# LSTM scan on one core: the closing product of each gate group streams 8 columns in place of 32

### What does this kernel compute?

```python
# x (8, 256, 256), h0 = cond (8, 256), Wx and Wh (256, 1024), b (1024,), weight (256, 256), all float32
xW = einsum('ntd,dk->ntk', x, Wx) + b
def step(carry, xw_t):                  # 256 steps, one after the other
    a = xw_t + prev_h @ Wh
    i, f, o = sigmoid(a[:, :H]), sigmoid(a[:, H:2*H]), sigmoid(a[:, 2*H:3*H])
    g = tanh(a[:, 3*H:])
    next_c = f * prev_c + i * g
    next_h = o * tanh(next_c)
x = x + hs                              # hs: next_h of all steps
ys = cond / sqrt(256)
d = rsqrt(einsum('bi,io->bo', ys * ys, weight * weight) + 1e-8)
out = x + einsum('bsi,io->bso', x * ys[:, None, :], weight) * d[:, None, :]
```

### What was edited?

A new helper, `last_product`, multiplies the same weights with the 8 columns of the step alone and adds into the 8 columns of the step alone. It stands in place of `lo(gate, h, 1)` for all four gates and both halves, 8 times a step. For O, the order of the six products is another too: `lo` of `k` = 0 moves behind the `hi` and `low_weight` products of `k` = 1.

```diff
+                def last_product(gate, h):
+                    to, cols, _ = gate_at(q, h, gate)
+                    return nc.tensor.matmul(to[:, s, :], wh_hi[:, 1, cols], H_lo[1][:, s % WIN, s % WIN],
+                                            start=False, stop=True, skip_group_check=True)
...
-                lo(F, 0, 1)
-                lo(F, 1, 1).then_inc(f_summed, 1)
+                last_product(F, 0)
+                last_product(F, 1).then_inc(f_summed, 1)
...
-                lo(G, 0, 1)
-                lo(I, 0, 1).then_inc(ig_summed[0], 1)
+                last_product(G, 0)
+                last_product(I, 0).then_inc(ig_summed[0], 1)
...
-                lo(G, 1, 1)
-                lo(I, 1, 1).then_inc(ig_summed[1], 1)
+                last_product(G, 1)
+                last_product(I, 1).then_inc(ig_summed[1], 1)
...
                     for k in range(KC):
                         hi(O, h, k)
                         low_weight(O, h, k)
-                        ins = lo(O, h, k)
-                    ins.then_inc(o_summed[h], 1)
+                    lo(O, h, 0)
+                    last_product(O, h).then_inc(o_summed[h], 1)
```

### Where does the old version spend its time?

How to read it: one execution, slowest core, us unless ns; L and a number is a source line. 1 busy time by engine, 2 the same in 40 slices (tenths; PEclk the granted TensorE clock), 3 DMA queues, 4 the chain that set the end, 5 groups by cost and what they waited for, 6 DMA issues and landing times.

```text
span 499.3 us, 31104 instructions
## 1 busy us (share of the span) xinstructions
PE 474.2 (95%) x13134; PEld 427.6 (86%) x13145; DVE 352.2 (71%) x2481; ACT 267.6 (54%) x1869; POOL 7.3 (1%) x19
## 2 busy tenths in 40 slices
PE   8999999999999999999999999999999999999886
PEld 5888988889888898988889898898988889888774
DVE  6577677676677767677776777767677776777775
ACT  3556555555645655555555554555555565555553
POOL 5000000000000000000000000000000000000000
PEclk9899999999999999999999999999999999999999
DMA  6000000000000000010000000000000000000000
GB/s 222 14 4 3 5 26 3 5 26 3 26 4 14 15 5 24 4 26 3 5 26 5 24 5 17 12 5 26 3 25 5 3 25 5 13 5 14 3 5 24
DMA packets 5660, 8.57 MB, mean 17 GB/s; under 512 B 624, under 2 KB 5008, under 8 KB 5520
## 3 DMA queue, kind: packets, MB, share of 16 engines
q1 hardware_dynamic: 5360, 6.44, 4.5%
q10 hardware_dynamic: 160, 0.14, 0.1%
HBM read 4.48 MB, written 2.10 MB: 13 GB/s over the span
## 4 chain that ended last, share of the span: by engine, by line
PE 73%; ACT 17%; DVE 7%; issue 3%; DVEq 0%
PE ig_ps L762 34%; PE fo_ps L762 26%; ACT scan_in L312 6%; DVE H_hi L458 6%; ACT so L316 6%; PE fo_ps L681 5%; ACT tc L320 4%; PE side_ps L696 3%; PE ig_ps L681 2%; PE side_ps L700 1%; PE side_ps L661 1%; PE side_ps L851 1%; DVE chunk_max L404 0%; PE ig_ps L690 0%; PE ig_ps L844 0%
## 5 line engine op out<-in xcount | busy, mean ns | idle before, releaser
L762 PE MATMUL ig_ps<-H_hi,wh_lo 128*128 128x32 f16 x2550 | 243.5, 176 | 0.0
L762 PE MATMUL ig_ps<-H_hi,wh_hi 128*128 128x32 f16 x2550 | 243.3, 176 | 0.0
L762 PE MATMUL fo_ps<-H_hi,wh_hi 128*128 128x32 f16 x1530 | 180.0, 181 | 18.4 <-DVE H_hi L458 3.8
L762 PE MATMUL ig_ps<-H_lo,wh_hi 128*128 128x32 f16 x2550 | 192.2, 176 | 0.0
L762 PE MATMUL fo_ps<-H_hi,wh_lo 128*128 128x32 f16 x1530 | 173.0, 176 | 0.0
L762 PEld LDWEIGHTS fo_ps<-H_hi,wh_hi 128*128 128x128 f16 x1530 | 115.1, 96 | 61.1 <-DVE H_hi L458 52.5
L762 PEld LDWEIGHTS ig_ps<-H_hi,wh_hi 128*128 128x128 f16 x2550 | 161.6, 96 | 0.0
L762 PEld LDWEIGHTS ig_ps<-H_hi,wh_lo 128*128 128x128 f16 x2550 | 161.6, 96 | 0.0
L308 ACT ACTIVATE forget<-fo_ps 128x16 f32<-128x16 f32 x255 | 47.0, 184 | 189.3 <-PE fo_ps L762 189.3
L762 PE MATMUL fo_ps<-H_lo,wh_hi 128*128 128x32 f16 x1530 | 145.4, 178 | 0.0
L762 PEld LDWEIGHTS ig_ps<-H_lo,wh_hi 128*128 128x128 f16 x2550 | 130.8, 96 | 0.0
(11 more groups left out here) (115 smaller groups left out, 369.0 us busy)
## 6 DMA issues: line engine op xcount, KB each, us to landing
out_dram<-o_sb SPq DMA_DIRECT2D x16, 128.0 KB, 2.3
x_in<-in_x_dram SPq DMA_DIRECT2D x15, 128.0 KB, 2.9
wh_sb<-in_L_cond_Wh_dram SPq DMA_DIRECT2D x2, 512.0 KB, 4.4
wx_sb<-in_L_cond_Wx_dram SPq DMA_DIRECT2D x2, 512.0 KB, 6.7
w_sb<-in_L_cond_weight_dram SPq DMA_DIRECT2D x1, 256.0 KB, 7.3
x_in<-in_x_dram ACTq DMA_DIRECT2D x1, 128.0 KB, 5.2
bias_rows<-in_L_cond_b_dram SPq DMA_DIRECT2D x3, 4.0 KB
cond_sb<-in_cond_dram ACTq DMA_DIRECT2D x1, 8.0 KB
```

The costliest lines, as they stand in the source:

```text
L762: return nc.tensor.matmul(to[:, window, :], w[:, k, cols], part[k][:, s % WIN], start=False, stop=True, skip_group_check=True)
```

### How fast was the old version?

| what | value |
|---|---|
| median of three executions | 500.79 us |
| profiled execution | 501.1 us, span 499.3 us |
| TensorE matmul (PE) | 474.2 us busy, 95% |
| TensorE weight load (PEld) | 427.6 us, 86% |
| VectorE (DVE) / ScalarE (ACT) | 352.2 us, 71% / 267.6 us, 54% |
| chain that ended last | PE 73%, ACT 17%, DVE 7%, issue 3% |
| granted TensorE clock, mean of the run | 0.997 |
| the same from 20 to 25 us, PE matmuls started | 0.77, 115 |
| the same from 200 to 210 us, PE matmuls started | 1.00, 274 |

### What was predicted before the run?

The prediction took a step to be bound by a loop through TensorE, ScalarE and VectorE. Saving 11 ns in 180 steps gave 500.8 - 2.0 = 498.8 us; it stated 498.9 us, range 494.5 to 501.5.

### Faster or slower?

New time over old: 0.9952, so close to no change.

The kernel takes 498.42 us (median of six executions, 498.19 to 499.44) against 500.88 us for the kernel before (six executions, 500.48 to 502.17). The ratio is 0.9952, 95% interval 0.9939 to 0.9965, so about 2.5 us or 0.5% faster. The forecast was 498.9 us.

A forecast was written before the change was run, and what follows sets the result against it.

The forecast's parts named there:

- the count of the steps that gain: TensorE's waits for H_hi: 180 steps gain 11 ns each, 2.0 us in all; the other 75 gain nothing.
- the way round the loop: Each step: TensorE's products for F, G, I, ScalarE's tanh and sigmoid, VectorE's H_hi, then TensorE again; no size of its own.
- the closing product of I in half 1 carries the gain: On the chain right before the tanh: its end about 11 ns sooner shortens steps where TensorE waits for H_hi.
- Narrower products are not issued faster: TensorE's product spacing: left at 25.6 ns, since nothing in the rows says it follows the columns at this size.
- The size of the end: Last product's own time on TensorE: 0.47 ns a column, so 8 columns end about 11 ns sooner than 32.
- a time near 483 us: Rival, 10%: spacing follows columns at 0.42 ns each; six closing products on the chain give 60 ns a step, 15 us.
- a slower kernel, with 515 us: Clock rival: fewer columns make TensorE less active, low-clock stretches return through much of the run; slower had 0.12.

### Why was the prediction right?

The forecast was 498.9 us with a range of 494.5 to 501.5; 498.42 us were measured (its own sum came to 498.8, and nothing is given for the 0.1 between them). Two steps of it missed all the same: the count of the steps that gain, and the way round the loop. F, G, I and O are the gate sums, each in two halves; the close of a sum is its last product, the one that raises the semaphore. H_hi and H_lo are the high and the low part of the new state.

- **Main cause: one end comes 10 ns sooner, in every step.** Every step waits for the close of I in half 1, and an 8-column product ends after 166 ns instead of 176 by the profile, which models these ends; the tanh that waits for it starts 202.6 ns behind the start of that product instead of 212.6. With that one product of 48 narrowed the kernel took 498.95 us, against 500.87 before (ratio 0.9963, 0.9950 to 0.9977). With F's closing product narrowed as well it took 498.28 us, and with all eight 498.37 us, so the other six and the new order of O's products bring nothing that can be seen. This step, that the closing product of I in half 1 carries the gain, was right.
- **Narrower products are not issued faster.** This step was right as well. The spacing stayed at 25 ns with 8 columns as with 32. With 8 columns in eight products that close nothing the kernel took 501.10 us against 500.71 (ratio 1.0008, 0.9998 to 1.0019). The Trainium skill, "TensorE: Matmul & The Clock Gate", section "Wait — 56ns, not 53.3ns?", says that starts never come closer than about 25 ns however few columns are streamed; the traces agree, with 25 ns at 32 and at 8 columns. The forecast had given 10% to a time near 483 us, for products that start closer together when they are narrower; no run shows anything of it.
- **The size of the end was right within 1 ns.** It was worked out as 11 ns from a 96-row, 128-column product and measured as 10 ns. The same page of the Trainium skill, section "Single matmul latency", lets the time of one product grow by its columns over 2.4 GHz; 24 columns are 10 ns by it, an estimate. The trace shows 10 (176 and 166 ns).
- **The count of the steps missed.** The prediction paid the gain in 180 of 255 steps, those in which TensorE shows a wait for H_hi, and said that in the others TensorE runs through with side products. The 180 were misread: they are 167 waits of the weight load and 13 of the product, and the 13 lie in steps already counted, so 167 steps show a wait. And the count was the wrong one in any case. The step is 1,864 to 1,869 ns at all 16 places in a block before and 1,854 to 1,857 after, so all steps gained. A step with more side products shows why the wait isn't seen. Four rows of the timeline of the kernel before:

```profile
203.97 0.47 PE L681 MATMUL fo_ps<-XT,wx_sb 128*128 128x128 f32 x2
...
204.28 0.39 PE L696 MATMUL side_ps<-w_sb,Z 128*128 128x128 f32 x2
...
204.34 0.17 DVE L458 TENSOR_TENSOR H_hi<-so,tc 128x8 f16<-128x8 f32 x1
...
204.57 0.19 PE L762 MATMUL fo_ps<-H_hi,wh_hi 128*128 128x32 f16 x1
```

  The side products end at 204.67 us, so TensorE counts as busy when the next step's first product starts at 204.57. That start lies 0.23 us behind the start of H_hi, as in the step before it (202.47 and 202.70). The same holds for the middle 190 steps: the first product starts on average 1,145 to 1,149 ns after the forget activation of the step before at every place in a block, though the last side product started about 115 ns ahead of it at some places and about 400 ns at others. TensorE waited; the tail of the side products covered the wait. The term was mis-sized: 255 x 10.5 ns = 2.7 us by the profile (2.5 us in the medians), instead of 180 x 11 ns = 2.0 us. That the forecast came within 0.5 us is in part luck: with the waits read rightly, its way of counting gives 167 x 11 ns = 1.8 us.
- **The way from I's close round to itself was named wrongly.** The prediction let it run over the wait for H_hi at the step's first product. That wait is for H_hi of half 0, and it starts 921 to 923 ns after the forget gate whichever close is narrowed, also when the tanh of G and I of half 1 moves from 400 to 390 or 410 ns; so I's close in half 1 does not lead there. Two loops run side by side. Loop 0 goes from F's close over the forget gate, the kept part (forget gate times old cell), the scan and H_hi of half 0 to the first product of the next step and on to F's close. Loop 1 goes from I's close in half 1 over tanh, scan, H_hi and H_lo of half 1 to the wait for that H_lo, just ahead of F's last two products. Loop 1 set the 1,866 ns. With F's close alone narrowed, half 0 came 10 ns sooner and half 1 did not, and the kernel took 500.54 us against 500.71. With I's close alone the step fell by 9.3 ns in the trace, to 1,856.9 ns, and now half 1 came early: its H_hi started 11 ns sooner after the forget gate, and the first product behind the wait for H_lo started 25 ns behind the one before it, as any product does, so loop 0 set the step. Both together give 9.8 ns there, and 0.7 us more in the times than I's alone. How much of that last 0.7 us is F's is open: the trace's 0.5 ns a step makes only 0.1 us of it.
- **The clock did not turn the result.** The forecast gave 12% to a slower kernel, with 515 us, for which it shows no working, if stretches at a lower clock came back through the run. The clock was 1.00 in the windows from 30 us on up to the last few us. Near the start there were stretches at 1.2 GHz. The longest, in two of the first six executions of the change, put their time at 499.44 us, against about 498.3 for the other four: 1.1 us. Executions with as low a mean clock (0.99) also came in five of 25 of the kernel before, and in three of twelve with F's close alone narrowed. None of the change's eleven executions had a mean clock above 0.996, while of nine executions of the kernel before, taken beside five of these, seven had 0.999 or more. That fewer columns cost a few tenths of a us of clock is thus possible, and not shown.

### What carries over to other kernels?

In a chain of short dependent products like this one, where products of 8 columns start 25 ns apart as those of 32 do, the width of a product is paid at most once: at its end, and only where its end releases the next engine on the loop that sets the step. Narrow the product that raises the semaphore, and leave the others. Before counting the steps that will gain, compare the step lengths themselves: a wait can hide under the modelled tail of long products, and steps that are all equally long are most likely bound by the same loop. Waits of a weight load and of its product in one step are one wait, not two. Where two loops are within a few ns of each other, times relative to one event don't tell which of them sets the step; shorten one alone and see what stays behind.

### What was not expected?

- One product of 48 in a step, changed by 10 ns, moved the kernel by 1.9 us (500.87 to 498.95 us).
- A wait on TensorE costs more than its lateness. Behind the wait for H_lo of half 1, the next product but one starts 38 ns after its forerunner (1,615 and 1,653) in place of 25, and 39 ns at the head of the step, behind the wait for H_hi (1,146 and 1,185). With I's close alone narrowed, where the H_lo is there in time, it is 33 ns on average (1,611 and 1,644).
- The clock near the start differs from execution to execution of one and the same kernel: 25 executions of the kernel before had a mean granted clock of 0.99 to 1.00 and took 500.36 to 502.13 us.
